# A transformer layer with Taylor linear attention: the output projection of steps 19 to 31 moved in front of the masked product

## The edit

In steps 19 to 31 TensorE issues `proj_out(i - 3)` before `y_within(i)`. ScalarE takes the root `rms_sqrt(i - 1)` behind the copy of the state, and its partial sum before the square of y. VectorE does `rms_and_scale(i - 1)` behind `features_k(i + 1)`, then its partial sum, then empties the projection, and sums the square last. Steps 0 to 18 stay as they were.

```diff
+        def square_sums(i):
+            b = i % 2
+            e.wait_ge(aYS, i + 1)
+            e.tensor_reduce(cc(C_SS + 8 * b, 8),
+                            ysq[:].rearrange("p (h f) -> p h f", h=8, f=E),
+                            AX, ALU.add).then_inc(dRD, 1)
+        def sum_part(i):                                  # VectorE
+            if i in A1_SLOT and A1_SLOT.index(i) in A1_DVE:
+                n = A1_SLOT.index(i)
+                abs_sum(("a1", n), C_A1 + n)
...
@@ VectorE, step i
-            if i >= 1:
+            if 1 <= i < 19:
                 rms_and_scale(i - 1)
...
-            e.wait_ge(aYS, i + 1)
-            e.tensor_reduce(cc(C_SS + 8 * b, 8),
-                            ysq[:].rearrange("p (h f) -> p h f", h=8, f=E),
-                            AX, ALU.add).then_inc(dRD, 1)
-            if i >= 19:
+            if i < 19:
+                square_sums(i)
+                if side_unit(i) is not None and side_unit(i)[0] == "qk":
+                    empty_qk(B + 1)
+                sum_part(i)
+            else:
+                rms_and_scale(i - 1)
+                sum_part(i)
                 empty_wo(i - 3)
-            if side_unit(i) is not None and side_unit(i)[0] == "qk":
-                empty_qk(B + 1)
-            if i in A1_SLOT and A1_SLOT.index(i) in A1_DVE:
-                n = A1_SLOT.index(i)
-                abs_sum(("a1", n), C_A1 + n)
+                square_sums(i)
+                if side_unit(i) is not None and side_unit(i)[0] == "qk":
+                    empty_qk(B + 1)
...
+        def sum_part(i):                                  # ScalarE
+            if i in A1_SLOT and A1_SLOT.index(i) in A1_ACT:
+                n = A1_SLOT.index(i)
+                abs_sum(("a1", n), C_A1 + n, sA1)
...
@@ ScalarE, step i
-            if i >= 1:
+            if 1 <= i < 19:
                 rms_sqrt(i - 1)
...
                 e.mul(st0[:], pST[:, 0:512], 1.0 / 32).then_inc(aS0, 1)
+            if i >= 19:
+                rms_sqrt(i - 1)
             if (i + 1) % 16 and i + 1 < NI:
                 features_q(i + 1)
             for t in turned_late(i):
                 empty_turned(t)
+            if i >= 19:
+                sum_part(i)
             e.wait_ge(pYD, i + 1)
             e.activation(ysq[:], pY[:, 512 * b:512 * b + 512],
                          AF.Square).then_inc(aYS, 1)
-            if i in A1_SLOT and A1_SLOT.index(i) in A1_ACT:
-                n = A1_SLOT.index(i)
-                abs_sum(("a1", n), C_A1 + n, sA1)
+            if i < 19:
+                sum_part(i)
...
@@ TensorE, step i
-            y_within(i)
-            if i >= 19:
+            if i < 19:
+                y_within(i)
+            else:
                 proj_out(i - 3)
+                y_within(i)
```

## The computation

```python
def taylor_exp(x):                       # 16 features -> 1 + 16 + 256
    x2 = (x[..., :, None] * x[..., None, :]).reshape(*x.shape[:-1], 256) / R2
    return jnp.concatenate([ones, x / RRD, x2 / RD], axis=-1)

xn = layernorm(x)
q, k = heads16(xn @ Wq.T), heads16(xn @ Wk.T)     # 16 heads of 16
v = heads64(xn @ Wv.T)                            # 16 heads of 64
A = jnp.tril(taylor_exp(q) @ taylor_exp(k).T)
y = A @ v
y = y * jax.lax.rsqrt(jnp.mean(y * y, axis=-1, keepdims=True) + 1e-5) * g
attn = y @ Wo.T
h = gelu(xn @ ternary(W1).T + b1)                 # ternary: by mean |W|
out = x + attn + h @ ternary(W2).T + b2
```

## Baseline

| | |
|---|---|
| median of 3 executions | 759.47 us (757.98 to 760.49) |
| the profiled execution | 760.95 us |
| its span on the slowest core | 759.2 us (cores: 753.8 to 759.2) |
| TensorE busy | 691.8 us, 91% |
| VectorE / ScalarE / GpSimd busy | 55% / 32% / 13% |
| chain that ended last | TensorE 81%, ScalarE 6%, DMA 5%, issue 4%, VectorE 2%, GpSimd 2% |
| granted TensorE clock, mean of the cores | 0.99 to 0.993 |

### One profiled run, no edit

The page is one execution under the profiler, slowest core; times in us unless marked ns, Lnnn a source line. Parts: engine busy times, 40 slices in busy tenths (PEclk is TensorE's granted clock), DMA queues, the critical chain, the costliest instruction groups (busy, mean ns, idle before and its releaser), DMA issues.

```text
span 759.2 us, 11498 instructions; the slowest of 8 cores (753.8 to 759.2 us)
## 1 busy us (share of the span) xinstructions
PE 691.8 (91%) x4050; PEld 335.8 (44%) x4050; DVE 417.8 (55%) x623; ACT 243.4 (32%) x322; POOL 99.1 (13%) x131
## 2 busy tenths in 40 slices
PE   2777888877789888999999999999999999999998
PEld 1344544544445444444444444444444444444443
DVE  6667564678577566276556435351554554401653
ACT  3456666657557443222333333333100000000000
POOL 3112222224122211000000001010010000000000
PEclk9999999999999999999999999999999999999999
DMA  7974464766848624659786614533353676200883
GB/s 155 204 161 103 87 122 92 171 146 194 216 143 261 201 69 128 171 198 303 216 281 175 213 56 131 200 114 110 111 200 133 206 223 195 98 1 20 244 232 115
DMA packets 65415, 121.49 MB, mean 160 GB/s; under 512 B 22096, under 2 KB 28112, under 8 KB 65360
## 3 DMA queue, kind: packets, MB, share of 16 engines
q1 hardware_dynamic: 46752, 64.46, 28.0%
q0 software_dynamic: 18608, 56.30, 27.2%
HBM read 103.30 MB, written 16.78 MB: 158 GB/s over the span
## 4 chain that ended last, share of the span: by engine, by line
PE 81%; ACT 6%; DMA 5%; issue 4%; DVE 2%; POOL 2%; SPq 0%; ACTq 0%; DVEq 0%; POOLq 0%
PE pST L1199 8%; PE pY L1221 7%; PE pSS L1199 7%; PE pST L1221 7%; PE pW L1199 7%; PE pW L1221 7%; PE pSS L1221 7%; PE pY L1199 7%; PE pSS L977 4%; PE pW L1134 4%; PE pW L977 4%; PE pSS L1134 3%; ACT Am L922 3%; DMA xr<-x 2%; PE pSS L966 2%
## 5 line engine op out<-in xcount | busy, mean ns | idle before, releaser
L1221 PE MATMUL pY<-w2t,hT 128*128 128x512 bf16 x256 | 66.0, 379 | 0.1
L1221 PE MATMUL pST<-w2t,hT 128*128 128x512 bf16 x256 | 66.0, 379 | 0.0
L1221 PE MATMUL pSS<-w2t,hT 128*128 128x512 bf16 x256 | 66.0, 379 | 0.0
L1221 PE MATMUL pW<-w2t,hT 128*128 128x512 bf16 x256 | 66.0, 379 | 0.0
L524 POOL TENSOR_SCALAR_AFFINE_SELECT Am<-Am 128x1024 bf16<-128x1024 bf16 x32 | 35.3, 1104 | 208.4 <-ACT Am L922 208.4
L1199 PE MATMUL pST<-xnT,w1t 128*128 128x512 bf16 x272 | 61.5, 379 | 0.0
L1199 PE MATMUL pSS<-xnT,w1t 128*128 128x512 bf16 x256 | 57.9, 379 | 0.4 <-DVE consts L705 0.4
L1199 PE MATMUL pW<-xnT,w1t 128*128 128x512 bf16 x256 | 57.9, 379 | 0.0
L1199 PE MATMUL pY<-xnT,w1t 128*128 128x512 bf16 x240 | 54.2, 379 | 0.0
L719 DVE TENSOR_SCALAR w1t<-stg,consts 128x2048 bf16<-128x2048 f32 (+1 forms) x18 | 21.0, 1165 | 54.1 <-PE pY L1199 53.9
L517 POOL DMA_DIRECT2D stg<-w1r x32 | 25.1, 784 | 163.3 <-DVE w1t L722 147.5
(11 more groups left out here) (185 smaller groups left out, 1043.0 us busy)
## 6 DMA issues: line engine op xcount, KB each, us to landing
stg<-w1r POOLq DMA_DIRECT2D x32, 1024.0 KB, 7.5
stg<-w2r SPq DMA_DIRECT2D x16, 1024.0 KB, 9.0
stg<-w2r POOLq DMA_DIRECT2D x16, 1024.0 KB, 7.1
xr<-x SPq DMA_DIRECT2D x16, 512.0 KB, 5.2
res_scr<-rst SPq DMA_DIRECT2D x16, 512.0 KB, 3.2
res<-res_scr SPq DMA_DIRECT2D x32, 256.0 KB, 3.6
xs<-x SPq DMA_DIRECT2D x32, 256.0 KB, 3.9
out<-osb SPq DMA_DIRECT2D x32, 256.0 KB, 2.5
```

What stands on the lines that cost most here:

```text
L1221: return e.matmul(out_bank(n), hT[:, j, 128 * t:128 * t + 128], w2t[8 * dh + j // 4][:, j % 4, :], start=(j == 0), stop=(j == NJ - 1))
```

## Timing with the edit

The kernel needs nearly the same time, 0.40% less.

| | before | after |
|---|---|---|
| median of 20 executions | 760.20 us (757.19 to 763.24) | 757.28 us (755.56 to 759.90) |
| ratio after / before, 95% interval | | 0.9960 (0.9950 to 0.9971) |
| span of the profiled execution, slowest core | 759.2 us | 754.2 us |
| from the first scores of step 19 to the feed-forward layer, median of 8 cores | 111.6 us | 108.9 us |
| feed-forward layer to the end, median of 8 cores | 457.0 us | 456.8 us |

The change makes the kernel 0.40% faster. What is saved ahead of the feed-forward layer arrives whole at the end.

A forecast was written before the change was run, and what follows sets the result against it. In steps 19 to 31 no engine was taken as full (TensorE busy 26.36 of 30 us); the step's chain of waits set the time. Savings of 0.5 + 0 + 1.6, about 2 us, gave 757.4 us, range 753.8 to 761.0.

The forecast's parts named there:

- Step 31: TensorE waited 2.06 us for the mask with the projection at hand; starting it then gives back 1.6 us, all kept.
- Ordinary steps: Steps from 19 where no other wait steps in: masked product no longer delays the projection, 0.3 to 0.5 us saved each.
- Late loads: Partial sums ahead of square and emptying wait for loads: steps 20, 23, 24 lose 1 to 2 us each.
- Steps 27 to 30: Projection waits for the copy of vk; masked product no longer hidden, 0.2 us per step, but no change overall.
- Steps 19 to 26: Savings of the ordinary steps less the losses to late loads: 0.5 us faster together.

## Afterwards

### Why the prediction was right

757.4 us was forecast and 757.28 us measured. That the two agree to 0.1 us is partly luck: the forecast took 2.1 us off the 759.47 us of three executions, and the measured gain is 2.9 us off the 760.20 us of twenty. The parts did not all come as they were put, either.

**The main cause.** Before, TensorE waited 2.06 us in step 31 for the mask with the projection of step 28 ready behind it. With the new order in that step alone, the step fell to 5.61 us on all eight cores and the kernel took 757.34 us, ratio 0.9968 to the kernel before (0.9949 to 0.9987). With the new order in steps 19 to 30 and not in 31, it stayed where it was (ratio 1.0006, 0.9986 to 1.0026). The whole change gives 0.9960 (0.9950 to 0.9971).

**Step 31, forecast at 1.6 us.** The wait was sized rightly: on a core that kept its clock the step went from 7.12 to 5.38 us, 1.74 us. What the forecast missed is the clock. On five of the eight cores in the profile of before, the granted clock fell to 0.50 (1.2 GHz) behind that wait and the projection took up to 5.30 instead of 3.61 us, so their step went from about 8.8 to 5.38 us. The row of step 31 that I read came from a core that had not lost its clock there. The same core had lost it in step 20: the first two lines are its TensorE in that step, the product that waited and the projection; the last two are the same on core 2 of the changed kernel.

```profile
200.97 0.61 PE L1001 MATMUL pW<-qkT,L 128*128 128x128 bf16 x8 [3.26 <-ACT Am L922]
202.42 5.30 PE L1134 MATMUL pSS<-wo_sb,yT 128*128 128x512 bf16 x16
...
200.63 0.61 PE L1022 MATMUL pW<-qkT,L 128*128 128x128 bf16 x8 [3.23 <-ACT Am L940]
201.22 3.61 PE L1155 MATMUL pSS<-wo_sb,yT 128*128 128x512 bf16 x16
```

A wait alone does not decide it: behind 3.26 us the projection took 5.30 us, behind 3.23 us it took 3.61. When the wait of step 31 was filled with eight idle products and the order left alone, all eight cores took 7.12 or 7.13 us and kept the full clock. The span averaged over the cores fell by 0.9 us, yet the time of the slowest core did not move clearly (ratio 0.9999, 0.9980 to 1.0018). So the clock's share is shown for the mean of the cores, and for the slowest core it stays open. The Trainium skill, "TensorE: Matmul & The Clock Gate", section "Loop structure matters more than you think", says that "Whether your matmuls stay warm", that is at the full clock, is determined by the loop nest. For the order of the units in step 31 the trace agrees (granted clock 0.50 before on five cores, 1.00 after on all eight).

**Ordinary steps, forecast at 0.3 to 0.5 us each.** Measured: 0.35, 0.32 and 0.28 us in steps 22, 23 and 24, and 0.1 us in 25 and 26; step 21 lost 0.2 us. The mechanism was as put: the projection waits for ScalarE's copy of the unit before it and no longer for the mask, and the late square pushes the next Am back.

**Late loads, forecast to cost steps 20, 23 and 24 1 to 2 us each.** The forecast was that ScalarE's partial sum, now ahead of the square of y, would wait for its load and hold the square and the next Am. I compare three profiles with the old order in these steps and three with the new one, 24 records of a core each.

- Step 23 pays nothing: 6.64 or 6.65 us in all 24 records with the new order. The sum waits for its load in step 23 on some cores (1.04 us on core 0 of the changed kernel), but there it ends at 230.9 us, when the masked product has only just run (230.06 us) and the square would have had to wait anyway. The forecast counted the delay of the sum and not the slack that the late masked product gives it.
- Step 24 takes 6.68 or 6.69 us in 17 of the 24 records and 6.90 to 7.84 us in seven. In six of these the load of step 23 came too late for the slack: the chain of waits goes through the sum, the square and Am, as forecast, and the step is 0.2 to 1.1 us longer. In the seventh, core 6 of the changed kernel, a write of the projection's result took 9.28 us to land and the emptying waited 3.08 us for its buffer.
- Step 20 follows the load with either order. ScalarE's sum of step 19 waited for its load on every core, 1.8 to 4.2 us. From the start of that sum to the scores of step 21 it is 8.2 us with the old order and 8.0 us with the new, on every core that keeps its clock. The medians of step 20 differ the other way, 7.9 us against 8.5 us, because step 19 is shorter by 0.25 us and the loads happened to land later in the median. In the mean the sum starts 7.7 us after the scores of step 19 with the old order and 7.9 us with the new, with standard errors of 0.2 us: no difference is shown. So the forecast charged to the change a lateness that the kernel before paid as well.

Put behind the square, the sum costs more: step 24 took 8.3 us on four cores and 9.8 to 9.9 us on the four where the clock fell, instead of 6.7 us.

**Steps 27 to 30, forecast at no change.** Step 27 lost 0.27 us, steps 28 to 30 nothing. The masked product, hidden before in the wait for ScalarE's copy of the next values (vk), is now paid, and the bank is ready that much earlier, as forecast.

**Steps 19 to 26, forecast at 0.5 us.** Without step 20 they gain 1.0 us by their medians. That is twice the forecast, with step 20 set by its load. But with the new order in steps 19 to 30 alone the span averaged over the cores fell by only 0.2 us, with a standard error of 0.2, so no more than some tenths are shown at the end of the kernel.

**The two engines' orders,** which the forecast did not price, are what makes the move harmless. TensorE's new order alone took 773.3 us, 1.7% slower than before, since VectorE waited for the late square ahead of the full projection bank that TensorE needed next. Step 31 took 6.82 us instead of 5.38. The orders of ScalarE and VectorE turn a loss of 12 to 13 us into a gain of 3.

### What to carry to other kernels

Where a unit of work is moved in front of a wait, look for the step in which that unit is the only work left: here one step of thirteen gave nearly all of the gain, because the others had other waits of almost the same length. Moving work on one engine needs the consumers' program orders moved with it, or a late input holds a full buffer. Read a wait of some microseconds on TensorE together with the granted clock behind it, on every core and not on the slowest alone. Where a step varies from core to core, find what it follows before blaming the change: here step 20 followed the landing of one load, with either order.

### What the runs showed of the hardware

A wait of 2.06 us, behind a step that TensorE spent with the usual short pauses, was enough for the granted clock to fall to 0.50 on five of eight cores, and not on the other three with the same program and the same wait. With the wait grown to 2.42 us it fell on four of eight. With 0.33 us left of it, it fell on none. The fall cost 1.5 to 1.7 us on sixteen 128x512 products.

A longer wait did not make the fall sure. In step 20 of the changed kernel TensorE waited 3.13, 3.23 and 3.19 us on cores 0, 2 and 4, and the granted clock stayed at 1.00; behind 2.34 us on core 6 the projection took 4.75 us.

In the profiled execution of the changed kernel the write of a 512 KB result to the chip's memory took 9.28 us to land once on core 6, against a median of 4.7 us.
